# Two attention steps' QK pairs in a row, with the PSUM banks split four for scores and two for fillers

**Profile.** One profiled execution on the slowest core, in us unless ns is written; L12 is line 12 of the kernel. 1 busy time (PEld: TensorE's weight loads), 2 busy tenths in 40 slices (PEclk: granted clock), 3 DMA queues, 4 the chain that ended last, 5 costly groups with the idle time before them and its releaser, 6 DMA issues.

```text
span 3299.8 us, 36627 instructions; the slowest of 8 cores (3287.1 to 3299.8 us)
## 1 busy us (share of the span) xinstructions
PE 3124.6 (95%) x14311; PEld 1334.6 (40%) x14592; DVE 556.2 (17%) x878; ACT 920.8 (28%) x1379; POOL 154.5 (5%) x256
## 2 busy tenths in 40 slices
PE   4769999999999986999999999999999999999999
PEld 2334333333333332444444444444444444444444
DVE  4431344444444351000000000000000000000001
ACT  2323877777777750000000000000000000000000
POOL 1120000000000000000000000000000000000000
PEclk9989999999999998999999999999999999999999
DMA  5233333333333346644444444467544444444442
GB/s 129 71 84 61 58 58 69 76 62 90 58 58 90 58 99 157 128 76 76 76 76 75 77 77 77 77 154 163 117 77 77 77 77 77 76 76 76 76 87 86
DMA packets 78296, 279.33 MB, mean 85 GB/s; under 512 B 8368, under 2 KB 24880, under 8 KB 57648
## 3 DMA queue, kind: packets, MB, share of 16 engines
q0 software_dynamic: 34208, 192.95, 34.0%
q1 hardware_dynamic: 43920, 84.01, 7.9%
HBM read 436.31 MB, written 33.55 MB: 142 GB/s over the span
## 4 chain that ended last, share of the span: by engine, by line
PE 91%; DMA 4%; DVE 2%; issue 2%; ACT 1%; POOL 0%; SPq 0%; DVEq 0%; ACTq 0%; POOLq 0%
PE PS L618 60%; PE PS L166 19%; PE PS L520 6%; PE PS L496 5%; DMA h_d<-HO 1%; DMA Wv<-Wv 1%; DMA acc_d<-AC 1%; DMA Wq<-Wq 1%; DVE xnb L286 0%; PE PS L297 0%; DVE st L272 0%; DVE st L273 0%; DVE CB L533 0%; DMA AC<-xT 0%; ACT TH L391 0%
## 5 line engine op out<-in xcount | busy, mean ns | idle before, releaser
L618 PE MATMUL PS<-HBa,WB 128*128 128x512 bf16 x4515 | 990.2, 379 | 7.8 <-ACT HBa L630 2.7
L618 PE MATMUL PS<-HBb,WB 128*128 128x512 bf16 x4516 | 990.2, 379 | 7.6 <-ACT HBb L630 2.7
L508 ACT ACTIVATE eT<-PS,p 128x512 bf16<-128x512 f32 x972 | 620.0, 685 | 206.5 <-PE PS L496 206.2
L618 PEld LDWEIGHTS PS<-HBa,WB 128*128 128x128 bf16 x4608 | 450.9, 98 | 547.5 <-issue 4.7
L618 PEld LDWEIGHTS PS<-HBb,WB 128*128 128x128 bf16 x4608 | 450.7, 98 | 546.9 <-issue 3.6
L166 PE MATMUL PS<-XN,W 128*128 128x512 bf16 x1985 | 595.8, 385 | 37.7 <-DVE HO L401 31.5
L643 DVE SCALAR_TENSOR_TENSOR UO<-PS,cv,UO 128x512 f32<-128x512 f32 x32 | 24.0, 751 | 1934.1 <-PE PS L618 1822.6
L630 ACT ACTIVATE HBa<-PS,cv 128x1024 bf16<-128x1024 f32 x64 | 71.2, 1113 | 926.4 <-PE PS L618 926.4
L520 PE MATMUL PS<-eT,V 128*128 128x512 bf16 x956 | 293.5, 379 | 11.3 <-DVE CB L533 9.6
L630 ACT ACTIVATE HBb<-PS,cv 128x1024 bf16<-128x1024 f32 x64 | 71.2, 1113 | 800.4 <-PE PS L618 800.4
L166 PEld LDWEIGHTS PS<-XN,W 128*128 128x128 bf16 x2048 | 162.1, 98 | 270.6 <-issue 147.5
(11 more groups left out here) (49 smaller groups left out, 723.5 us busy)
## 6 DMA issues: line engine op xcount, KB each, us to landing
WB<-h1sl POOLq DMA_DIRECT2D x64, 1024.0 KB, 8.2
WB<-h2sl POOLq DMA_DIRECT2D x64, 1024.0 KB, 8.0
W<-w POOLq DMA_DIRECT2D x64, 512.0 KB, 5.4
xin<-xk SPq DMA_DIRECT2D x32, 512.0 KB, 3.9
h_d<-HO SPq DMA_DIRECT2D x128, 128.0 KB, 3.5
WB<-w3sl POOLq DMA_DIRECT2D x16, 1024.0 KB, 8.1
AC<-xT SPq DMA_DIRECT2D x32, 256.0 KB, 3.4
acc_d<-AC SPq DMA_DIRECT2D x32, 256.0 KB, 3.6
```

Source lines behind the costliest of these rows:

```text
L508: t = bank_free[bank] = ACT.do(lambda e, bank=bank, slot=slot, h=h: e.activation(eT[slot][:, :], BK[bank], AF.Exp, bias=p2[:, h * 32 + kt: ...
L618: f = lambda e, o=o, W=W, c=c, n=n, src=src: e.matmul(o, W[:, c, :], src[:, c, n * 512:(n + 1) * 512], start=(c == 0), stop=(c == 31))
```

**Timings so far.**

| What | Value |
|---|---|
| median of three runs | 3298.08 us |
| the profiled execution, its time and span | 3301.3 us, 3299.8 us |
| TensorE busy, whole span | 3124.6 us (95%) |
| 600 to 900 us: TensorE, ScalarE, VectorE busy | 294.10, 229.64, 135.12 us of 300 |
| 1200 to 1300 us (attention over, the rest of the fillers drained): TensorE busy, granted clock | 61.48 us of 100, 0.83 |
| the stretches from 1400 us on: TensorE busy | 1881.30 us of 1900 |

**Task.**

```python
xn = layernorm(x)                                  # x: 4 x 4096 x 1024
q, k, v = heads(xn @ Wq + bq), heads(xn @ Wk + bk), heads(xn @ Wv + bv)   # 16 heads of 64
attn = softmax(q @ k.T / 8 + slope[h] * (key_pos - query_pos))
a = (attn @ v) @ Wo + bo
h = silu(xn @ w1.T * s1) * (xn @ w2.T * s2)        # 1024 -> 4096, ternary weights
h = gelu(h @ h1.T * t1); h = gelu(h @ h2.T * t2)   # 4096 -> 4096, twice
out = x + a + h @ w3.T * s3                        # 4096 -> 1024
```

**Modification.** Events are taken two at a time: the QK matmuls of both come first, then half of the fillers, the AV matmuls of one earlier event, a quarter of the fillers, the AV matmuls of the other, and the last quarter. Scores get four banks (0, 1, 2, 5) and the fillers two (6, 7); behind attention the fillers get the other four as well. There are eight exp buffers for six, the two new ones in the place of the second denominator buffer, so that a normalisation waits for the one before it.

```diff
-    eT = [sb(f"eT{i}", [128, 512], BF16, DYN_AT + 1024 * i) for i in range(6)]
+    eT = [sb(f"eT{i}", [128, 512], BF16, DYN_AT + 1024 * i if i < 6 else 47104 + 1024 * (i - 6)) for i in range(8)]
-    DN = [sb(f"DN{i}", [128, 512], F32, 45056 + 2048 * i) for i in range(2)]
+    DN = sb("DN", [128, 512], F32, 45056)
-    f_bank = deque([5, 6, 7])
+    f_bank = deque([6, 7])
-    s_bank = deque([0, 1, 2])
+    s_bank = deque([0, 1, 2, 5])
-    t_av = [None] * 6
+    t_av = [None] * 8
...
-        DVE.wait(t_a)
-        t = DVE.do(lambda e: e.tensor_copy(DN[i][0:64, :], CA[i][64:128, :]))
+        DVE.wait(t_a, t_norm[1 - i])
+        t = DVE.do(lambda e: e.tensor_copy(DN[0:64, :], CA[i][64:128, :]))
...
-            slot = n_e[0] % 6
+            slot = n_e[0] % 8
...
-    prev = None
-    for ev in events:
-        cur = qk(ev)
-        credit += rate
-        k = int(credit)
-        credit -= k
-        pump((k + 1) // 2)
-        if prev is not None:
-            av(prev)
-        prev = cur
+    prev = []
+
+    def after_av(item):
+        av(item)
         norm_step()
         if wo_at:
             wo_at[0][0] -= 1
             if wo_at[0][0] == 0:
                 urgent.append(wo(wo_at.popleft()[1]))
+
+    for b in range(0, len(events), 2):
+        cur = [qk(ev) for ev in events[b:b + 2]]
+        credit += rate * len(cur)
+        k = int(credit)
+        credit -= k
+        pump((k + 1) // 2)
+        k -= (k + 1) // 2
+        if prev:
+            after_av(prev[0])
         pump(k // 2)
-    av(prev)
+        if prev:
+            after_av(prev[1])
+        pump(k - k // 2)
+        prev = cur
+    for item in prev:
+        after_av(item)
...
+    f_bank.extend([0, 1, 2, 5])
     drain()
```

More of the change, by code:

```diff
@@ L454, in norm @@
     def norm(qc, P, i, t_a, t_b):
-        DVE.wait(t_a)
-        t = DVE.do(lambda e: e.tensor_copy(DN[i][0:64, :], CA[i][64:128, :]))
+        DVE.wait(t_a, t_norm[1 - i])
+        t = DVE.do(lambda e: e.tensor_copy(DN[0:64, :], CA[i][64:128, :]))
         yield
         DVE.wait(t_b)
-        t2 = DVE.do(lambda e: e.tensor_copy(DN[i][64:128, :], CB[i][0:64, :]))
+        t2 = DVE.do(lambda e: e.tensor_copy(DN[64:128, :], CB[i][0:64, :]))
         yield
@@ L463, in norm @@
         for c in range(4):
-            t = DVE.do(lambda e, c=c: e.reciprocal(DN[i][:, 128 * c:128 * c + 128], DN[i][:, 128 * c:128 * c + 128]))
+            t = DVE.do(lambda e, c=c: e.reciprocal(DN[:, 128 * c:128 * c + 128], DN[:, 128 * c:128 * c + 128]))
             yield
         DVE.wait(t)
-        DVE.do(lambda e: e.tensor_tensor(CA[i][0:64, :], CA[i][0:64, :], DN[i][0:64, :], ALU.mult))
-        t = DVE.do(lambda e: e.tensor_tensor(CA[i][64:128, :], CB[i][64:128, :], DN[i][64:128, :], ALU.mult))
+        DVE.do(lambda e: e.tensor_tensor(CA[i][0:64, :], CA[i][0:64, :], DN[0:64, :], ALU.mult))
+        t = DVE.do(lambda e: e.tensor_tensor(CA[i][64:128, :], CB[i][64:128, :], DN[64:128, :], ALU.mult))
         yield
```

**Estimate beforehand.** The prediction took TensorE's path to bound attention, where it hardly waits. Its terms, 53 - 35 - 15 + 5 = 8 us faster, gave 3290 us, with a range of 3258 to 3314.

**Outcome.** Change in run time: +0.47%.

The changed kernel takes 3315.83 us (median of 9 runs, 3302.68 to 3317.56) beside 3297.59 us for the kernel before in the same session: ratio 1.0047, 95% interval 1.0033 to 1.0061. Forecast were 3290 us, 8 us faster. The profiled execution took 3316.72 us. In some executions, of the kernel before too, four of the cores show a lower granted clock and the time is some per cent longer; the ratios and the times of the experiments leave these out, and of the kernel with the late weight loads, which was profiled in such a one, core 4 is read, which was undisturbed.

The account below looks back on a forecast made before the run.

Parts of the forecast that it names:

- the drain's term: Behind attention: six filler banks fill part of TensorE's long wait for the gate's stores, 5 us gained.
- What paired QKs save: Inside attention: two QK pairs in a row pay layout entry and exit once, 0.2 us per 264 double steps, 53 us.
- the fillers' two banks: Inside attention: tanh behind four exps frees banks late, 0.25 to 0.46 us on about 100 of 132 units, 35 us back.
- the AV sums and the output projection: Inside attention: head changes within double steps and less slack with two banks cost 15 us more than today's 7.8 us.
- Its terms inside attention: Inside attention: 53 us saved by paired QKs, less 35 for filler banks and 15 for AV sums and output projection.
- The way to a slower result that the prediction named: Inside attention: second pair's weight loads not overlapping, half the 53 us saved, filler banks stalling; about 3308 us; slower: chance 0.30.

Follow-up runs that it names:

- the kernel with the late weight loads: The changed kernel with all six banks, its four weight loads held until VectorE has the last output-projection sum; 3290.47 us, ratio 0.9982 to the kernel before.

**Why the prediction was wrong.**

**The main cause is behind attention, not in it.** The prediction gave the drain, the stretch behind attention in which the rest of the fillers run and which gets six filler banks for three, a gain of 5 us, and counted only that TensorE would wait less for the gate's stores. It did (31.5 us before, 14.9 after, beside a new wait of 8.7 for the gate's weights). But the six banks also let TensorE run through the last output projection without waiting, in 14.0 us instead of 22.3 on the slowest core; as attention and the gate units were done 10.6 us earlier too, it ended at 1281.5 instead of 1300.4 us, and with it came the four weight loads that wait for that end. They now meet the small transfers that the projection's sums on VectorE wait for: two of these waits rose to 13.6 and 14.7 us, against 3.1 to 3.2 when the loads were held back. The two sums sit in PSUM banks 0 and 1, which the first matmuls of the hidden layers (the first slab) need, and these waited 32.1 us. From the last QK to them it took 108.6 us instead of 89.0 on that core, and 99.1 instead of 84.8 in the median of the cores. That is the step of the prediction that failed: the drain's term, 5 us gained, which came to 14 to 20 us lost, because it left out what TensorE's earlier end sets off.

**This was shown from both sides.** With the six banks given to the drain of the kernel before, and attention untouched, the first slab waited 31 to 35 us and the kernel took 0.80% longer (interval 0.59 to 1.02). With the change whole but the weight loads held until VectorE had the last sum, the slab's wait was 7.0 us and the kernel took 0.18% less than before (0.06 to 0.29). So the loss needs the early loads beside the transfers. It also needs a slab that asks for a bank held by one of the late sums: with the last projection kept out of banks 0 and 1 the first slab started at once, the fourth waited 13.0 us, and the time equalled that of the kernel before (ratio 1.0000). With three banks behind attention, in another order than before, the third slab waited 11.6 us and the ratio was 1.0022.

While the loads ran, a 256 KB load took 9.8 us to land in the median and a store 10.0; with them held back 3.2 and 3.4. The Trainium skill, in "DMA: Bandwidth & Descriptors", section "Queues, rings and completion order", says that a DMA engine takes turns between the queues it has work for, a packet at a time. This fits the trace, in which the weight loads and the small transfers are on different queues and both are in flight; how the engines took turns was not measured.

**What paired QKs save was right.** The prediction took a QK pair for about 0.42 us, some 0.2 of it for entering and leaving the layout with a matmul in each half of the array, and expected two pairs in a row to pay this once, 53 us over 264 double steps. A second pair costs 0.21 us (from the QKs to the next filler 0.53 us instead of 0.32). Without the waits attention would have become about 56 us shorter on core 0: 902.9 us less 10.9 in steps that overran their 1.72 us before, 892.2 less 55.9 in double steps that overran 3.24 us after. The Trainium skill, in "TensorEngine Tiling (Array Packing)", section "Key Properties", says that a change of the tiling mode drains the engine. The trace is in line with it, with 0.2 us saved where one such change in and out goes; the draining itself is in no row.

**What comes back inside attention was right in kind, and for the filler banks in size.** The prediction put 35 us on the fillers' two banks, whose tanh queues behind four exps: 0.25 to 0.46 us on each of about 100 gate units. Measured are double steps of 3.44 and 3.66 us instead of 3.24, and on core 0 27.5 us in 53 steps that list the wait and 7.5 in 37 that don't, 35.0 in all. That the sum agrees to the microsecond is luck: the steps that list the wait lost 0.52 us each, the others 0.2. For the AV sums and the output projection it put 15 us over the kernel before; on core 0 they came to 20.0 us where the kernel before had 10.0, so 10.0 more. Its terms inside attention left a gain of 3 us; the measured one was 10.7 on core 0 and 7.0 between the cores' medians. So attention's net gain is small because most of the paired QKs' 56 us went back into waits. With the fillers shifted so that the tanh comes ahead of the exps, the gate bank's waits vanished, attention fell from 895.5 to 850.9 us in the median, and the kernel, with the loads held back too, took 1.40% less than before (0.92 to 1.89).

**The way to a slower result that the prediction named didn't happen.** It was that the second pair's weight loads wouldn't overlap the first pair, at 3308 us. The second pair cost 0.21 us, the pace of a single matmul, so they did overlap; the kernel got slower for the reason above.

**What to carry to other kernels.**

More buffers for one engine let it finish earlier, and whatever is released by that finish moves too: ask what starts then, and which transfers it will run beside. Where banks change hands between two stages, write down which bank the last late result sits in and which stage's first unit asks for it. When two work streams share an in-order engine, the phase between them decides whether a short operation stands ahead of a burst or behind it.

**What the runs showed of the hardware that was not expected.**

Four weight loads in flight, 1024 KB each, raised the median time of a 256 KB load on another queue from 3.2 to 9.8 us and that of a 256 KB store from 3.4 to 10.0. VectorE's wait for such a buffer, which is stored and loaded again for each sum, rose from 3.1 to 3.2 us to 13.6 and 14.7, and to 20.5 in one run. A wait of 0.2 us for a bank didn't show among the listed waits, since the matmul before is drawn to its modelled end (0.39 us, at a pace of 0.215): 37 steps on one core lost 0.2 us each with none listed. They were found in the distance from one QK to the next.
